# Softmax and linear attention on one core: the last queries of a group scaled one step later, the set-up work put into other slots

## The chip, the cores and the metric

One core of one Trainium2 chip runs the whole program. The metric is the device time of one execution in microseconds, as the median of several runs. The host only lays the inputs out in memory.

## The reference, cut to what matters

The input x is 4 x 2048 x 512 (batch, tokens, features). It is normalised over the features, and two branches read the result: causal linear attention with 16 heads of 32, and an attention block of 16 heads over two sequences of 1024 tokens whose head outputs are weighted by a router. In the call at hand the second branch sees all of x, so its softmax runs over 2048 keys. Cut to what is computed:

```python
xn = layernorm(x)
# branch 1: q, k = elu(xn @ wq) + 1, elu(xn @ wk) + 1;  v = xn @ wv; one scan over the tokens
S_kv = S_kv + k_t v_t^T;  z = z + k_t
out1 = ((q_t S_kv) / (q_t z + 1e-6)) @ wo
# branch 2
q, k, v = heads(xn @ Wq.T + bq), heads(xn @ Wk.T + bk), heads(xn @ Wv.T + bv)
q_scaled = (q / norm(q) + query_embedding) * softplus(temperature)
h = softmax(q_scaled k^T / sqrt(32)) v
gates = top-3 router over h and a shared share;  out2 = (h * gates.sum()) @ Wp.T + bp
return x + out1 + out2
```

## The kernel before, in words

The 16 heads make four groups of four heads, each 128 columns wide. With four batches there are 16 pairs of batch and head group, and each pair has four blocks of 512 tokens: 64 blocks in all, four to a pair. Below, "group" is such a pair. Products of TensorE are made in pairs of f16 parts (a high part and the low rest), so every weight, every normalised x and every scaled query is split in two: ScalarE rounds the high part, VectorE subtracts it.

The program has three stretches. The first, the set-up, loads 16 tiles of x, normalises and turns them, squares the weights to find bounds for the f16 scales, and computes the softplus of the temperatures. The loop over tiles is written out for every engine: VectorE's `for i in range(TT + 3)` (from line 1720) takes the statistics of tile i, normalises tile i - 1 and keeps the low part of tile i - 3, and at fixed i it also does `temps` (line 1577, at `TEMPS_AT`) and `norms_of` (line 1597, at `NORMS_OF`); ScalarE's `for t in range(TT)` keeps the high part of tile t and at `SQUARES_AT` squares one group's 128 x 3072 weights with `square_w` (line 815); TensorE turns the tiles and sums the squares with `norms` (line 1116) two tiles behind.

The second stretch is four steps, s = -4 to -1, that only prepare. The third is 64 steps, s = 0 to 63, each of 16 slots kt. In step s the engines attend block s (a slot takes one tile of 128 keys: `score` on TensorE, `exps` on ScalarE, the sum of the exponentials `add_up` on VectorE, `weigh` on TensorE), prepare block s + 4 (six projections, scaling of queries and keys, the linear attention's products), finish the linear attention of block s + 3 and the softmax of block s - 1, normalise one more tile of x, and project finished outputs. What belongs to which slot is written out by hand in a `step` function of each engine (SyncE from line 617, ScalarE from line 997, TensorE from line 1353, VectorE from line 1968). Each engine works strictly in that order; semaphores join the engines.

The queries of block n are made so: projected in step n - 4 (or in the slot before, for the first blocks), their norms taken, one over the norm spread over the partitions through memory by SyncE (`rq`, slot 7); then VectorE multiplies (`scale_q`, line 1805), ScalarE rounds (`split_q`, line 899), VectorE subtracts (`split_q`, line 1810). For the first three blocks of a group this happens in slot 2 of the following step: `deferred(s - 1)` names the block. For the last block of a group (n % 4 == 3) it happens in slots 11, 12 and 13 of the same step. VectorE's slot 12 also has `phi_q` (line 1841), on which TensorE's `key_query` waits, and its slot 13 `add_o` (line 1921), whose result frees the PSUM bank that `key_query` writes.

Between groups each engine reads a flag and branches to the usual or to a wide path (a rescan of the maxima). Only the usual one is taken here. ScalarE and TensorE keep all four steps of the group in either path; VectorE's usual path only has three semaphore increments and jumps on to the four steps. TensorE waits at the branch for the low parts of all four blocks' queries.

In steps -4, -3 and -2 the raw weights of groups 1, 2 and 3 are split, six pieces of 128 x 512 each, at the slots `SPLITS`; in slot 15 SyncE stores both parts to memory (`store_weights`, line 586). The output weights are split at `SPLITS_WOP`. SyncE issues nearly all transfers from one queue in program order: each step's slot 11 and 13 store the newest tile of x, load x of the block after next, and load the next raw tile (`load_x`, line 489), whose statistics VectorE takes in slot 1 of the following step (`tile_stats`, line 1678).

Of the kernel before, what the change touches and what calls it, by code (L numbers as in the profile page):

```python
# [17 lines left out]
KC = D // P  # L18
# [55 lines left out]
def deferred(s):  # L74

    n = prepared(s)
    return n if n is not None and n % NB < NB - 1 else None
# [136 lines left out]
def build(nc, x_d, w6_d, wop_d, wg_d, bqkv_d, bp_d, bg_d, temp_d, qe_d, out_d):  # L214
# [10 lines left out]
    with ExitStack() as ctx:  # L225
# [210 lines left out]
        SPLITS, SPLITS_WOP = (3, 4, 6, 9, 12, 14), ((-3, 15), (-2, 15), (-1, 3), (-1, 4))  # L436
# [8 lines left out]
        NORMS_AT, TEMPS_AT, SQUARES_AT, NORMS_OF = 15, (8, 10, 12), (2, 4, 6, 8), (8, 10, 12, 14)  # L445
# [15 lines left out]
        def _(sp):  # L461
# [150 lines left out]
            for s in range(FIRST, LAST):  # L612
# [6 lines left out]
                for kt in range(TT):  # L619
# [68 lines left out]
                    if kt == TT - 1 and split_group(s) is not None:  # L688
                        store_weights(split_group(s))
# [117 lines left out]
        def _(act):  # L807
# [7 lines left out]
            def square_w(g):  # L815
                act.wait_ge(wraw_in[g], 16)
                if g >= 2:
                    act.wait_ge(n2_done, g - 1)
                s_.activation(wsq[g % 2][:], w_raw[g][:], ACT.Square).then_inc(wsq_ready, 1)
# [40 lines left out]
            for t in range(TT):  # L860
                keep_x(t, (X0, X1, X2)[t % 3])
                if t == 7:
                    act.wait_ge(temp_ready, 1)
                    s_.activation(tnt[:], tnt[:], ACT.Exp).then_inc(act_const, 1)
                if t == 9:
                    act.wait_ge(temp_ready, 2)
                    s_.activation(tnt[:], tnt[:], ACT.Ln).then_inc(act_const, 1)
                if t in SQUARES_AT:
                    square_w(SQUARES_AT.index(t))
# [127 lines left out]
            def step(s, wide):  # L997
# [6 lines left out]
                for kt in range(TT):  # L1004
# [14 lines left out]
                    if kt == 2 and deferred(s - 1) is not None:  # L1019
                        split_q(deferred(s - 1))  # L1020
# [35 lines left out]
                    if kt == 12 and n is not None and deferred(s) is None:  # L1056
                        split_q(n)
# [37 lines left out]
            for ig in range(NIG):  # L1095
                nc.switch_bb(f"act_wide{ig}", parent=home)
                for h in range(HG):
# [14 lines left out]
        def _(pe):  # L1112
# [34 lines left out]
            for t in range(TT):  # L1147
                if t >= 3:
                    pe.wait_ge(xlo_kept, t - 2)
                turn_x(t, (X0, X1, X2)[t % 3])  # L1150
                if t - 2 in SQUARES_AT:
                    norms(SQUARES_AT.index(t - 2))
# [357 lines left out]
            for ig in range(NIG):  # L1510
                pe.wait_ge(qlo_done, (ig + 1) * NB)
# [21 lines left out]
            for ig in range(NIG):  # L1533
                nc.switch_bb(f"pe_wide{ig}", parent=home)

                pe.wait_ge(exped, ig * NQ * TT * 2)
# [21 lines left out]
        def _(dve):  # L1558
            v_ = nc.vector

            def linker(sem_):

                count = [0]
# [7 lines left out]
            link = linker(dve_link)  # L1571
# [396 lines left out]
            def step(s):  # L1968
                n, p, mp, t = prepared(s), trailing(s), ended(s), norm_tile(s)
                lag = 1 if no_output(s) else 0  # L1970
                for kt in range(TT):
# [21 lines left out]
                    if kt == 2:  # L1993
# [4 lines left out]
                        if deferred(s - 1) is not None:  # L1998
# [28 lines left out]
                    if kt == 2 and deferred(s - 1) is not None:  # L2027
# [47 lines left out]
            home = nc.cur_bb  # L2075
            for s in range(FIRST, 0):
                step(s)
            for ig in range(NIG):
# [35 lines left out]
            for ig in range(NIG):  # L2114
                nc.switch_bb(f"dve_wide{ig}", parent=home)
                g = ig % NG
                for h in range(HG):
                    with dve.Fori(0, TT) as r:
# [12 lines left out]
                        v_.tensor_copy(mrow[h * HD:h * HD + 2, bass.ds(r * P, P)], X1[0:2, 0:P]).then_inc(scan_row, 1)  # L2131
                dve.br(f"dve_next{ig}")
# [34 lines left out]
```

## Time and profile before

| | us |
|---|---|
| median of 3 runs (lowest, highest) | 3768.28 (3767.91, 3770.21) |
| the profiled execution, its time | 3771.89 |
| its span, first to last instruction | 3770.1 |
| TensorE busy in the span | 3657.0 |
| VectorE busy | 3359.8 |
| ScalarE busy | 2704.5 |
| GpSimd busy | 667.0 |

The set-up ends at about 71 us, the four preparing steps at about 195 us, the 64 attending steps fill the rest. Times of rows are microseconds from the start of the span. In rows PE is TensorE's matmul, PEld its weight load, DVE VectorE, ACT ScalarE, POOL GpSimd, SP SyncE; L1808 is line 1808 of the kernel.

### The profile page before, as it was taken

How to read it: one execution, taken by the hardware profiler on the slowest of the kernel's cores; microseconds unless marked ns; L12 is line 12 of the kernel's file. 1: busy time of each engine (PE TensorE's matmuls, PEld its weight loads, DVE VectorE, ACT ScalarE, POOL GpSimd, SP SyncE). 2: the span in 40 equal slices, each digit the busy share in tenths (PEclk: the TensorE clock that was granted, in tenths of full speed). 3: DMA queues.
4: the chain of work that ended last, by engine and by line, in shares of the span. 5: the costliest groups of instructions: out<-in, count | busy, mean ns of one | idle time of the engine just before them, and what ended most of it. 6: DMA issues, size and time to landing. Idle time of an engine off the chain costs nothing.

```text
span 3770.1 us, 147046 instructions
## 1 busy us (share of the span) xinstructions
PE 3657.0 (97%) x65560; PEld 1715.3 (45%) x65560; DVE 3359.8 (89%) x3512; ACT 2704.5 (72%) x2681; POOL 667.0 (18%) x277
## 2 busy tenths in 40 slices
PE   5899999999999999999999999999999999999999
PEld 3644444444444444444444444444444444444333
DVE  7689999999999999998999989999888888988997
ACT  4477787777777777777777777777777777777663
POOL 4111111111121221121121221221011010010121
PEclk8899999999999999999999999999999999999999
DMA  6422333222333333333432433433222222322233
GB/s 229 135 67 67 77 70 79 61 75 66 101 72 92 94 79 100 79 94 85 95 90 73 114 72 87 101 75 98 65 78 79 76 77 61 97 61 66 76 94 107
DMA packets 414321, 326.29 MB, mean 87 GB/s; under 512 B 210328, under 2 KB 362360, under 8 KB 413044
## 3 DMA queue, kind: packets, MB, share of 16 engines
q1 hardware_dynamic: 412964, 308.43, 31.7%
q8 instruction: 519, 8.50, 1.0%
q10 hardware_dynamic: 720, 8.39, 0.5%
q14 instruction: 118, 0.97, 0.1%
HBM read 228.64 MB, written 75.48 MB: 81 GB/s over the span
## 4 chain that ended last, share of the span: by engine, by line
PE 84%; DVE 6%; ACT 5%; issue 4%; DMA 1%; SPq 0%; DVEq 0%; ACTq 0%; POOL 0%; POOLq 0%
PE ps L1166 32%; PE ps L1349 23%; PE ps L1335 18%; ACT prob L990 4%; PE ps L1250 3%; DVE acc L1904 2%; PE ps L1279 2%; PE ps L1213 2%; PE ps L1273 1%; PE ps L1295 1%; DMA et<-in_qe 1%; PE ps L1316 0%; DVE zc L1850 0%; PE ps L1259 0%; ACT r L934 0%
## 5 line engine op out<-in xcount | busy, mean ns | idle before, releaser
L990 ACT ACTIVATE prob<-ps 128x2048 f32<-128x2048 f32 x1024 | 1925.2, 1880 | 635.7 <-PE ps L1335 633.8
L1904 DVE TENSOR_TENSOR acc<-acc,prob 128x2048 f32<-128x2048 f32 x896 | 2077.4, 2319 | 28.3 <-ACT prob L990 7.5
L1349 PE MATMUL ps<-prob,v 128*32 128x512 f32 x8192 | 1091.0, 605 | 0.0
L1335 PE MATMUL ps<-q_hi,k_hi 32*128 32x512 f16 x4096 | 419.6, 384 | 32.5 <-ACT prob L990 26.3
L1166 PE MATMUL ps<-x_hi,w_hi 128*32 128x512 f16 x4096 | 443.8, 385 | 3.4 <-DVE w_lo L1666 2.4
L1166 PE MATMUL ps<-x_lo,w_hi 128*32 128x512 f16 x4096 | 442.9, 384 | 0.0
L1166 PE MATMUL ps<-x_hi,w_lo 128*32 128x512 f16 x4096 | 442.0, 384 | 0.0
L1335 PE MATMUL ps<-q_hi,k_lo 32*128 32x512 f16 x4096 | 408.6, 374 | 0.6 <-issue 0.4
L1335 PE MATMUL ps<-q_lo,k_hi 32*128 32x512 f16 x4096 | 408.6, 374 | 0.0
L798 POOL TENSOR_TENSOR rn<-ss,minus_half 128x16 f32<-128x16 f32 x64 | 232.9, 3639 | 822.2 <-ACT ss L892 822.2
L1349 PEld LDWEIGHTS ps<-prob,v 128*32 128x32 f32 x8192 | 161.1, 108 | 433.3 <-issue 433.0
L751 POOL TENSOR_TENSOR rstd<-rstd_in,minus_half 128x1 f32<-128x1 f32 x64 | 78.0, 1219 | 1572.7 <-DVE rstd_in L1685 1572.7
L1166 PE MATMUL ps<-wop_hi,fin 128*32 128x512 f16 x4096 | 349.5, 382 | 2.1 <-DVE y L1925 2.1
L1166 PE MATMUL ps<-w_lo,x_hi 128*32 128x256 f16 x4096 | 305.0, 273 | 1.4 <-issue 1.4
L1166 PE MATMUL ps<-w_hi,x_hi 128*32 128x256 f16 x4096 | 305.2, 273 | 1.1 <-ACT k L909 0.9
L1166 PE MATMUL ps<-w_hi,x_lo 128*32 128x256 f16 x4096 | 305.0, 273 | 0.6 <-issue 0.6
L1335 PEld LDWEIGHTS ps<-q_hi,k_hi 32*128 32x128 f16 x4096 | 107.4, 91 | 379.4 <-ACT prob L990 252.7
L774 POOL TENSOR_TENSOR y<-y,bp 128x512 f32<-128x512 f32 x64 | 177.5, 2778 | 287.1 <-DMA y<-in_x 287.1
L765 POOL TENSOR_TENSOR xsum<-xsum,xn_hi 128x512 f32<-128x512 f32 x45 | 146.9, 3264 | 360.6 <-ACT xn_hi L858 360.6
L1166 PE MATMUL ps<-wop_lo,fin 128*32 128x512 f16 x2048 | 204.9, 382 | 0.0
L1166 PEld LDWEIGHTS ps<-x_hi,w_hi 128*32 128x32 f16 x4096 | 135.2, 98 | 145.3 <-issue 82.5
L1166 PEld LDWEIGHTS ps<-x_lo,w_hi 128*32 128x32 f16 x4096 | 135.1, 98 | 144.5 <-issue 83.7
(270 smaller groups left out, 4439.0 us busy)
## 6 DMA issues: line engine op xcount, KB each, us to landing
x_hi<-xhi_scratch SPq DMA_DIRECT2D x62, 512.0 KB, 4.2
x_lo<-xlo_scratch SPq DMA_DIRECT2D x62, 512.0 KB, 5.1
x_in<-in_x SPq DMA_DIRECT2D x64, 256.0 KB, 5.3
rq<-rq_scratch SPq DMA_DIRECT2D x64, 256.0 KB
rdl<-rdl_scratch SPq DMA_DIRECT2D x64, 256.0 KB
y<-in_x SPq DMA_DIRECT2D x64, 256.0 KB, 6.1
out<-y SPq DMA_DIRECT2D x64, 256.0 KB, 5.9
rden<-rden_scratch SPq DMA_DIRECT2D x63, 256.0 KB
```

The lines of the kernel that those rows point to most:

```text
L751: g_.tensor_tensor(rstd[:, i], rstd_in[:, i], minus_half[:, 0:1], ALU.pow).then_inc(ln_pow, 1)
L765: g_.tensor_tensor(xsum[:], xsum[:], xn_hi[:], ALU.add).then_inc(x_summed, 1)
L774: g_.tensor_tensor(y[i][:], y[i][:], bp[:], ALU.add).then_inc(y_biased, 1)
L798: g_.tensor_tensor(rn[:], ss[:], minus_half[:], ALU.pow).then_inc(rn_done, 1)
L990: s_.activation(prob[i % 3][:], ps[:, 0:HG, :], ACT.Exp, bias=-SHIFT, scale=inv_c[:, g:g + 1] if wide else 1.0 / CQK).then_inc(exped, 2)
L1166: last = t_.matmul(dst[tile, :], lhsT[:, tile], rhs, start=start, stop=stop)
L1213: last = t_.matmul(bk[rows32(h), :], ones_v[:], acc[:, h, :], start=True, stop=True)
L1250: last = t_.matmul(to[h % 2][:, cols128(j)], phkT[rows32(h), cols128(j)], phqT[rows32(h), cols128(j)], start=True, stop=True)
L1279: last = t_.matmul(X1[rows32(h), cols128(j)], st[rows32(h), i % NST, :], phqT[rows32(h), cols128(j)], start=False, stop=True, skip_group_c ...
L1335: last = t_.matmul(bank[h], kk[rows32(h), cols128(kt)], qq[rows32(h), :], start=(kk is kh and qq is qh), stop=(kk is kl and not wide))
L1349: last = t_.matmul(bank[OUT][rows32(h), :], v[m // NB % 2][:, kt, rows32(h)], prob[i % 3][:, h, :], start=(kt == 0), stop=(kt == TT - 1))
L1904: v_.tensor_tensor(acc[:], acc[:], prob[i % 3][:], ALU.add).then_inc(summed, 1)
```

## The change

- Queries: `deferred(s)` now names every block, so the last block of a group is scaled and split in slot 2 of the following step, which is the first of the next group. The slots 11, 12 and 13 lose these operations. TensorE waits at the branch for three of the four low parts, and for the last one in front of the first scores of that block, three steps later. As the step after the branch now begins with work on the old group, VectorE's first step of a group moves into its usual path (ahead of the jump), and the wide path gets a copy of it, with the scaling done ahead of the rescan.
- Weight splits: slots 2, 3, 4, 6, 7, 8 in place of 3, 4, 6, 9, 12, 14; the first two output weight pieces in slot 9 in place of 15; SyncE's store of both parts in slot 9 in place of 15.
- Squares of weights: two halves, at tiles 2 to 9, one per tile, in place of one whole at tiles 2, 4, 6, 8; TensorE's sums follow the second half.
- Temperatures: VectorE's parts at i = 10, 12, 14 in place of 8, 10, 12; ScalarE's exponential and logarithm two tiles later.

```diff
 def deferred(s):
-    n = prepared(s)
-    return n if n is not None and n % NB < NB - 1 else None
+    return prepared(s)
...
-        SPLITS, SPLITS_WOP = (3, 4, 6, 9, 12, 14), ((-3, 15), (-2, 15), (-1, 3), (-1, 4))
+        SPLITS, SPLITS_WOP = (2, 3, 4, 6, 7, 8), ((-3, 9), (-2, 9), (-1, 3), (-1, 4))
...
-        NORMS_AT, TEMPS_AT, SQUARES_AT, NORMS_OF = 15, (8, 10, 12), (2, 4, 6, 8), (8, 10, 12, 14)
+        NORMS_AT, TEMPS_AT, SQUARES_AT, NORMS_OF = 15, (10, 12, 14), (2, 3, 4, 5, 6, 7, 8, 9), (8, 10, 12, 14)
...
-                    if kt == TT - 1 and split_group(s) is not None:
+                    if kt == 9 and split_group(s) is not None:
                         store_weights(split_group(s))
...
-            def square_w(g):
+            def square_w(g, i):
...
-                s_.activation(wsq[g % 2][:], w_raw[g][:], ACT.Square).then_inc(wsq_ready, 1)
+                ks = slice(i * KC // 2, (i + 1) * KC // 2)
+                ins = s_.activation(wsq[g % 2][:, ks], w_raw[g][:, ks], ACT.Square)
+                if i:
+                    ins.then_inc(wsq_ready, 1)
...
-                    if kt == 2 and deferred(s - 1) is not None:
+                    if kt == 2 and deferred(s - 1) is not None and not (wide and s % NB == 0):
                         split_q(deferred(s - 1))
...
-                    if kt == 12 and n is not None and deferred(s) is None:
-                        split_q(n)
...
                 pe.wait_ge(exped, 2 * i)
+                if kt == 0 and m % NB == NB - 1:
+                    pe.wait_ge(qlo_done, m + 1)
...
-                pe.wait_ge(qlo_done, (ig + 1) * NB)
+                pe.wait_ge(qlo_done, (ig + 1) * NB - 1)
...
-                    if kt == 11 and n is not None and deferred(s) is None:
-                        scale_q(n)
...
-                    if kt == 13 and n is not None and deferred(s) is None:
-                        split_q(n)
...
+                links_at.append(links[0])
+                step(ig * NQ)
                 dve.br(f"dve_next{ig}")
                 nc.switch_bb(f"dve_next{ig}", parent=home)
-                for s in range(ig * NQ, (ig + 1) * NQ):
+                for s in range(ig * NQ + 1, (ig + 1) * NQ):
                     step(s)
...
```

## Rows read from the trace of the kernel before

**Rows 1.** The page: shares of the chain that ended last, by engine.

```profile
PE 84%; DVE 6%; ACT 5%; issue 4%; DMA 1%; SPq 0%; DVEq 0%; ACTq 0%; POOL 0%; POOLq 0%
```

**Rows 2.** Windows, one per step, s = 19, 20, 21: length, busy (count), clock, DMA.

```profile
1207.59:1264.43 56.84, 56.02 (x1018) 26.15 (x1014) 55.07 (x67) 42.38 (x44) 11.94 (x4) 1.00 0.41 105
1264.43:1320.39 55.96, 55.86 (x1013) 25.94 (x1009) 50.05 (x43) 41.02 (x40) 13.02 (x4) 1.00 0.32 78
1320.39:1376.33 55.94, 55.84 (x1013) 25.98 (x1009) 51.58 (x47) 41.63 (x42) 10.84 (x4) 1.00 0.31 74
```

**Rows 3.** Waits over the whole span: who waited for whom, us, times, longest.

```profile
PE ps L1250 <- DVE y L1925: 5.6, 8, 1.1
...
PE ps L1250 <- DVE phqT L1844: 3.8, 5, 2.5
...
PE ps L1166 <- issue: 2.3, 4, 1.0
```

**Rows 4.** Timeline of steps 19 and 20, VectorE, then TensorE: start, length, operation, idle before.

```profile
1250.13 0.69 DVE L1808 TENSOR_TENSOR qb<-qb,rq 128x512 f32<-128x512 f32 x1
...
1254.26 0.74 DVE L1925 SCALAR_TENSOR_TENSOR y<-ps,u_o,y 128x512 f32<-128x512 f32 x1
...
1257.12 0.74 DVE L1814 SCALAR_TENSOR_TENSOR q_lo<-qb,c,q_hi 128x512 f16<-128x512 f32 x1
...
1270.86 2.29 DVE L1901 TENSOR_TENSOR acc<-prob,prob 128x2048 f32<-128x2048 f32 x1 [0.70 <-PE ps L1213]
...
1255.15 0.94 PE L1250 MATMUL ps<-phqT,phkT 32*128 32x128 f32 x12 [0.80 <-DVE y L1925]
```

**Rows 5.** Timeline of step -1: ScalarE, VectorE, TensorE.

```profile
186.74 0.68 ACT L934 ACTIVATE r<-ps,u_w 128x512 f32<-128x512 f32 x1
...
189.62 0.69 DVE L1808 TENSOR_TENSOR qb<-qb,rq 128x512 f32<-128x512 f32 x1 [2.90 <-DMA rq<-rq_scratch]
190.23 0.68 DVE L1844 SCALAR_TENSOR_TENSOR phqT<-e,r 128x512 f32<-128x512 f32 x1
...
190.97 1.16 PE L1250 MATMUL ps<-phqT,phkT 32*128 32x128 f32 x16 [2.55 <-DVE phqT L1844]
```

**Rows 6.** Timeline of the set-up, ScalarE and VectorE.

```profile
18.80 2.76 ACT L819 ACTIVATE wsq<-w_raw 128x3072 bf16<-128x3072 f32 x1 [3.62 <-DMA w_raw<-in_w]
...
22.09 0.69 DVE L1694 TENSOR_TENSOR x_lo<-ps,x_hi 128x512 f16<-128x512 f32 x1 [1.58 <-ACT x_hi L852]
...
24.15 0.68 DVE L1694 TENSOR_TENSOR x_lo<-ps,x_hi 128x512 f16<-128x512 f32 x1
...
29.06 0.17 DVE L1581 TENSOR_SCALAR tnt<-temp 128x16 f32<-128x16 f32 x1 [2.17 <-DMA et<-in_qe]
```

**Rows 7.** Timeline where step -3 ends and -2 begins: VectorE, TensorE.

```profile
129.53 1.28 DVE L1671 SCALAR_TENSOR_TENSOR wop_lo<-wop_raw,s_o,wop_hi 128x1024 f16<-128x1024 f32 x1
130.72 1.21 DVE L1863 TENSOR_TENSOR am<-ps,causal 128x1024 f32<-128x1024 f32 x1
...
132.15 0.39 PE L1224 MATMUL ps<-ident,dl 128*16 128x128 f32 x1 [2.71 <-DVE dl L1879]
```

**Rows 8.** Timeline late in step -4: VectorE, TensorE.

```profile
92.46 0.68 DVE L1839 SCALAR_TENSOR_TENSOR phkT<-e,r 128x512 f32<-128x512 f32 x1
...
93.29 0.63 PE L1295 MATMUL ps<-ident,phkT 128*128 128x128 f32 x4 [1.66 <-DVE phkT L1839]
```

**Rows 9.** SyncE's issues in step -2, VectorE's first use in -1, landing of L495.

```profile
155.88 0.54 SPq L495 DMA_DIRECT2D x_in<-in_x  x1
...
163.50 0.68 DVE L1683 BATCH_NORM_STATS2 stats<-x_in 128x6 f32<-128x512 f32 x1
...
DMA to landing us min/median/max: 4.2/5.3/6.6
```

**Rows 10.** Windows around the start of step -2, columns as in rows 2.

```profile
130.00:135.00 5.00, 2.85 (x29) 1.31 (x33) 4.83 (x16) 0.00 (x0) 0.29 (x1) 0.56 0.52 214
135.00:140.00 5.00, 5.00 (x109) 3.11 (x105) 2.33 (x4) 2.38 (x4) 3.72 (x2) 0.76 0.06 19
```

More of the change, by code:

```diff
@@ L861, in _ @@
                 keep_x(t, (X0, X1, X2)[t % 3])
-                if t == 7:
+                if t == 9:
                     act.wait_ge(temp_ready, 1)
                     s_.activation(tnt[:], tnt[:], ACT.Exp).then_inc(act_const, 1)
-                if t == 9:
+                if t == 11:
                     act.wait_ge(temp_ready, 2)
@@ L868, in _ @@
                 if t in SQUARES_AT:
-                    square_w(SQUARES_AT.index(t))
+                    square_w(*divmod(SQUARES_AT.index(t), 2))
             act.wait_ge(scales_ready, 1)
@@ L1096, in _ @@
                 nc.switch_bb(f"act_wide{ig}", parent=home)
+                split_q((ig + 1) * NB - 1)
                 for h in range(HG):
@@ L1150, in _ @@
                 turn_x(t, (X0, X1, X2)[t % 3])
-                if t - 2 in SQUARES_AT:
-                    norms(SQUARES_AT.index(t - 2))
+                if t - 2 in SQUARES_AT[1::2]:
+                    norms(SQUARES_AT.index(t - 2) // 2)
             pe.wait_ge(xlo_kept, TT)
@@ L1534, in _ @@
                 nc.switch_bb(f"pe_wide{ig}", parent=home)
+                pe.wait_ge(qlo_done, (ig + 1) * NB)
                 pe.wait_ge(exped, ig * NQ * TT * 2)
@@ L1559, in _, with linker @@
             v_ = nc.vector
-            def linker(sem_):
-                count = [0]
+            def linker(sem_, count):
                 def linked(ins):
@@ L1569, in linker @@
                 return linked
-            link = linker(dve_link)
+            links = [0]
+            link = linker(dve_link, links)
             def power_of_two(dst, src):
@@ L1966, in gate_gains, with step @@
                 dve.wait_ge(gain_ready, f + 1)
-            def step(s):
+            def step(s, scanned=False):
                 n, p, mp, t = prepared(s), trailing(s), ended(s), norm_tile(s)
@@ L1997, in step @@
                             gate_gains(gate_block(s - 1))
-                        if deferred(s - 1) is not None:
+                        if deferred(s - 1) is not None and not scanned:
                             scale_q(deferred(s - 1))
@@ L2026, in step @@
                         add_up(s, kt - 1)
-                    if kt == 2 and deferred(s - 1) is not None:
+                    if kt == 2 and deferred(s - 1) is not None and not scanned:
                         split_q(deferred(s - 1))
@@ L2075, in _ @@
             home = nc.cur_bb
+            links_at = []
             for s in range(FIRST, 0):
@@ L2116, in _ @@
                 g = ig % NG
+                scale_q((ig + 1) * NB - 1)
+                split_q((ig + 1) * NB - 1)
                 for h in range(HG):
@@ L2131, in _ @@
                         v_.tensor_copy(mrow[h * HD:h * HD + 2, bass.ds(r * P, P)], X1[0:2, 0:P]).then_inc(scan_row, 1)
+                links[0] = links_at[ig]
+                step(ig * NQ, True)
                 dve.br(f"dve_next{ig}")
```

## The prediction

> **What bounds the kernel now.** I read the chain of waits first, then windows by step, then the list of waits, and last the timelines around the places that the change touches.
>
> The chain is 84% TensorE, 6% VectorE, 5% ScalarE [rows 1]. The reader is to see that TensorE sets the pace and that only a wait of TensorE is worth time. The windows say where it waits. Step 21 has 55.84 us of TensorE work in 55.94 us and step 20 has 55.86 in 55.96: nothing to gain. Step 19, the last of its group, has 56.02 in 56.84, and VectorE is busy for 55.07 of it, against 50.05 in the step that follows [rows 2]. So in a group's last step VectorE is the engine that arrives late. The list of waits names the place: `key_query` (L1250) waits for `add_o` (L1925) 8 times, 5.6 us in all, and for `phi_q` (L1844) 5 times, 3.8 us in all [rows 3]. In the list of instructions behind these two rows the first wait is 0.80 us in steps 19, 23, 31, 35 and 39, 0.22 us in 27 and 43, and 1.15 us in 59; the second is 0.33 us in steps 3, 7 and 15, 0.30 us in step -4 and 2.55 us in step -1. The rest of the change lies in the first 195 us, where no attention covers anything and waits of VectorE and ScalarE count too.
>
> **Last queries, attending steps.** In step 19 `scale_q` runs on VectorE at 1250.13, ahead of `add_o` at 1254.26, and TensorE starts `key_query` at 1255.15 after 0.80 us of idling [rows 4]. `scale_q` lasts 0.69 us, but the next operation starts 0.61 us behind its start (189.62 to 190.23, rows 5), so that is what it holds VectorE. VectorE has no gap up to `add_o`, so without `scale_q` the bank is free 0.6 us earlier. That gives min(wait, 0.6) a time: 5 x 0.60 + 2 x 0.22 + 0.60 = 4.0 us, and 3 x 0.33 = 1.0 us for the waits on `phi_q`, which stands behind `scale_q` too. With waits too short for that list, 0.3 us in all, the term is 5.3 us. What is late next is `add_o` still, by 0.2 us, then nothing: TensorE's own work. `split_q` at 1257.12 (0.74 us) also goes, but nobody waits behind it here.
>
> The same 0.6 + 0.7 = 1.3 us come back in slot 2 of the next step. Step 20 has 50.05 us of VectorE work in 55.96, so it goes to about 51.4, where step 21, which already does this for its own block, has 51.58 and no wait of TensorE [rows 2]. Part of it falls into the 0.70 us that VectorE idles ahead of 1270.86 [rows 4]. ScalarE's `split_q` moves along, at 41 of 56 us busy. If that cover failed, the cost would be at most what is moved, 1.3 us a group, 21 us in all; I take 0, since the nearest row, step 21, shows it done at 0. The added wait of TensorE at `score` of a last block looks at a result three steps old: 0. Range of this term: 0 to 6 us, less that failure, which is a rival below.
>
> **Last queries, step -1.** VectorE reaches `scale_q` of block 3 and stands 2.90 us for `rq` to land; `phi_q` runs behind it at 190.23, although its input was ready at 186.74 + 0.68 = 187.42. TensorE waits 2.55 us for `phi_q` and starts at 190.97 [rows 5]. With `scale_q` gone `phi_q` ends by 188.1, before TensorE is free (190.97 - 2.55 = 188.42). So the 2.55 us go, and about 0.25 us more, as the following mask no longer stands behind `split_q`: 2.8 us. The transfer of `rq` is then used after the branch and has 10 us. From 1.5 us (if the pieces behind are held by something that I don't see) to 5 us (if the clock gains too, see below).
>
> **Set-up.** VectorE is the pacemaker here: it idles 1.58 us at 22.09, for a tile that ScalarE keeps only after a whole square of 2.76 us, and 2.17 us at 29.06, for the table `et` [rows 6]. VectorE takes 24.15 - 22.09 = 2.06 us a tile, so with temperatures two tiles, 4.1 us, later the second wait goes entirely. With halves of 1.4 us ScalarE returns to the tiles 1.4 us earlier, and then spends on a tile a half and a copy (0.68 us for L934 of the same size, rows 5), 2.1 us, near VectorE's own; I charge 0.6 us for jitter between the two. 1.58 + 2.17 - 0.6 = 3.1 us. From 0.8 (ScalarE paces at 2.3 us for eight tiles and the tables are as late as now) to 3.75.
>
> **Step -4.** The pieces of slots 9 and 12 now stand in slots 7 and 8. In slot 7 VectorE has its long scaling of constants, and the `phk` result that TensorE waits 1.66 us for comes right behind it, at 92.46 [rows 8]. Two weight splits, each like the 0.74 us of `q_lo` (the same operation and size, rows 4) and overlapping a little, now lie between: -1.3 us. From -2 to 0.
>
> **Ends of steps -3 and -2.** At the end of step -3 VectorE does a weight split and an output weight piece of 1.28 us right before the mask at 130.72, and TensorE waits 2.71 us for the value behind the mask [rows 7]; step -2 ends the same way, with the same 2.71. With these moved to slots 8 and 9, where VectorE idles, the mask starts about 1.28 + 0.7, and with the earlier end of the mask before it 2.2 us earlier. The store of split weights, moved with them, now goes ahead of SyncE's loads in slots 11 and 13. The raw tile is issued at 155.88, lands at most 6.6 us later (162.5), and is used at 163.50: 1.0 us to spare [rows 9], less 2.2 us of earlier need, less the time behind the stores (2 x 6 x 128 x 512 f16, 1.6 MB, 7 us at the 214 GB/s of rows 10, most of which is the time that SyncE now leaves unused; I take up to 2 us). So VectorE waits for x about 1 to 3 us at the start of steps -2 and -1; its gaps in these steps (busy 2.33 of 5 us right behind, rows 10) take most of that.
>
> Row and rule on the clock: in the 5 us around that wait the granted clock is 0.56, in the next 5 us 0.76, with TensorE busy for 2.85 and 5.00 us [rows 10]; that is 2.85 x 0.44 + 5.00 x 0.24 = 2.5 us of work lost at 1.2 instead of 2.4 GHz. If the clock falls again, about as early as now, half of the earlier 1.1 us of work is at the low level, and 2.2 becomes 1.7 us a step end. I take 1.7 and charge 0.25 each for x: 2 x 1.45 = 2.9 us. From -2 (x waits 3 us uncovered, twice) to +9.4 (2.2 + 2.5, twice). The Trainium skill (TensorE: Matmul & The Clock Gate, "What's actually happening") says that an idle TensorE drops to 1.2 GHz and sustained work lifts it to 2.4; the trace agrees in its sense, and by that rule the shorter wait would keep the clock up, which is the upper rival below.
>
> **Sum.** 5.3 + 2.8 + 3.1 - 1.3 + 2.9 = 12.8 us. The profiled execution took 3771.89 us, 3.6 above the median of the runs. 12.8 from it gives 3759.1; from the median 3768.28, 3755.5. I predict 3755.5.
>
> **Rivals.**
>
> *The clock stays up* at the two ends: +2 x 2.5 us, so 17.8 us less, 3750.5. For it: the wait that precedes the fall shrinks from 2.71 to about 0.5 us. Against: around it TensorE does very small products, and in step -4 the clock fell without such a wait. 0.15.
>
> *The stores ahead of the loads cost what the splits give.* VectorE waits about 3 us for x in steps -3, -2 and -1, TensorE with it for 2 of these: 12.8 - 6 = 7, so 3761. For it: the margin of 1.0 us. Against: VectorE's gaps behind. 0.16.
>
> *VectorE's work comes back in the next step*, so that the 5.3 us in the attending steps don't show: the move does not do what it says. 12.8 - 5.3 = 7.5, 3761. For it: VectorE is busy 89 to 92% there. Against: step 21. 0.06.
>
> *The jump costs a refetch.* VectorE's jump out of the usual path moves from directly behind the branch to the end of a whole step. If the engine then has to fetch instructions anew, it stands still, and TensorE behind it. TensorE shows such stalls of its own ("issue"), up to 1.0 us [rows 3]. Two of these a group would be 32 us over 16 groups: 12.8 - 32, so 3787, slower. It decides from 12.8 / 16 = 0.80 us of TensorE time a group. Against: ScalarE and TensorE already have this form (four steps, then the jump), and the chain holds 0% of ACTq and DVEq [rows 1]. The Trainium skill (Runtime: NRT & Kernel Launch, "Instruction fetch mechanics") has the rule that a taken branch out of the fetched stretch stalls for a transfer; here the target directly follows in the code, so by it nothing should be lost. 0.04.
>
> **Chances and range.** The forecast has 0.59, with 3748 to 3761 as its own range (gain 7.5 to 20). Wandering of TensorE's issue stalls by a few us is in that. The four rivals have 0.15, 0.16, 0.06, 0.04. The range 3745 to 3764 takes in the first three with their own scatter and leaves out the jump and extremes of either side. 0.2%, about 7.5 us, is what a measurement of this kernel can tell from no change; faster by that is a time under 3760.7. Forecast and clock together give 0.74, less 0.07 for the forecast's own upper edge, plus a little of the second and third rival: 0.70. Same 0.25, slower 0.05.
>
> **What would show it.** Right: in groups' last steps of the changed kernel about 0.7 us less where step 19 stands now, and `key_query`'s wait for `add_o` at 0.1 us; the next step unchanged within 0.1; no wait of VectorE for `rq`; no wait for `et` in the set-up; at the ends of steps -3 and -2 a wait of TensorE under 1 us. Wrong: `key_query` waiting as long for `add_o`; first steps of a group longer; waits of VectorE for x of over 2 us in steps -3 to 0; a gap of VectorE at each end of a group's first step.

## The result, and the profile after

The changed kernel takes 3752.01 us (median of 6 runs, 3748.02 to 3755.22), the kernel before beside it 3768.81 (6 runs). The ratio is 0.9957, 95% interval 0.9947 to 0.9967, so 12 to 20 us less. The forecast was 12.8 us less and a time of 3755.5. Measured once more beside the experiments, the changed kernel took 3756.17 us, ratio 0.9967 [0.9954, 0.9979]. By their medians the gain is 16.8 and 12.5 us. Single terms of 2 or 3 us are therefore taken from profiles, step by step, and from several profiles where they hold the same work.

The profiled execution took 3749.19 us with a span of 3747.4 us, against 3771.89 and 3770.1 before: 22.7 us less, more than the medians differ. Counted from the first `exps` of step 0, 13.4 us of it lie before step 0 (197.15 to 183.73), 0.9 in step 0, 9.5 in steps 1 to 62, and the last step is 1.1 us longer.

The page's chain has the same order as in [rows 1], with one point less for VectorE and for "issue":

```profile
PE 85%; ACT 5%; DVE 5%; issue 3%; DMA 1%; SPq 0%; ACTq 0%; DVEq 0%; POOL 0%; POOLq 0%
```

Windows of steps 19, 20 and 21 of the changed kernel, columns as in [rows 2]:

```profile
1190.42:1246.67 56.25, 56.03 (x1018) 26.13 (x1014) 54.25 (x65) 41.78 (x43) 11.94 (x4) 1.00 0.41 106
1246.67:1302.64 55.97, 55.87 (x1013) 25.93 (x1009) 51.14 (x45) 41.62 (x42) 10.85 (x4) 1.00 0.31 78
1302.64:1358.58 55.94, 55.84 (x1013) 25.98 (x1009) 51.60 (x47) 41.62 (x42) 10.85 (x4) 1.00 0.30 74
```

Step 19 has two VectorE instructions fewer (x65 for x67), 0.82 us less of VectorE work, and is 0.60 us shorter with the same TensorE work. Step 20 has them instead (x45 for x43) and keeps its length: 55.97 for 55.96.

TensorE's waits, columns as in [rows 3], and the places in steps 19 and 20 that answer to [rows 4]:

```profile
PE ps L1251 <- DVE y L1928: 1.6, 6, 0.6
...
PE ps L1167 <- issue: 1.3, 3, 0.9
...
PE ps L1251 <- DVE am L1866: 1.0, 1, 1.0
```

```profile
1236.50 0.74 DVE L1928 SCALAR_TENSOR_TENSOR y<-ps,u_o,y 128x512 f32<-128x512 f32 x1
...
1237.39 0.94 PE L1251 MATMUL ps<-phqT,phkT 32*128 32x128 f32 x12 [0.20 <-DVE y L1928]
...
1252.33 0.67 DVE L1811 TENSOR_TENSOR qb<-qb,rq 128x512 f32<-128x512 f32 x1
```

`key_query`'s wait for `add_o` is down from 5.6 to 1.6 us; in step 19 it is 0.20 us, the 0.2 that the prediction's working left as late next (its list of signs has 0.1). The wait for `phi_q` has gone from the list. `scale_q` now stands at 1252.33, in the next step, in front of a sum that had slack.

The set-up, answering to [rows 6], and TensorE's first product of the key projection, which stood at 71.48 before and now starts 3.27 us earlier:

```profile
18.20 1.48 ACT L819 ACTIVATE wsq<-w_raw 128x1536 bf16<-128x1536 f32 x1 [3.69 <-DMA w_raw<-in_w]
...
20.20 0.69 DVE L1697 TENSOR_TENSOR x_lo<-ps,x_hi 128x512 f16<-128x512 f32 x1 [0.36 <-ACT x_hi L854]
...
30.17 1.04 DVE L1584 TENSOR_SCALAR tnt<-temp 128x16 f32<-128x16 f32 x1
...
68.21 0.62 PE L1167 MATMUL ps<-x_hi,w_hi 128*32 128x512 f16 x4 [1.15 <-DVE kshift L1714]
```

VectorE's wait of 1.58 us is 0.36, and the one of 2.17 us for `et` is gone.

Late in step -4, answering to [rows 8]: two splits now stand right before `phkT`, and TensorE's wait for it has grown from 1.66 to 2.98 us.

```profile
88.25 1.41 DVE L1669 SCALAR_TENSOR_TENSOR ws_lo<-w_raw,s_w,ws_hi 128x512 f16<-128x512 f32 x2
89.58 0.69 DVE L1842 SCALAR_TENSOR_TENSOR phkT<-e,r 128x512 f32<-128x512 f32 x1
...
90.41 0.63 PE L1296 MATMUL ps<-ident,phkT 128*128 128x128 f32 x4 [2.98 <-DVE phkT L1842]
```

Step -1, answering to [rows 5]: `phi_q` follows `r` at once (177.71 + 0.68 = 178.39), and TensorE starts `key_query` without the 2.55 us of idling.

```profile
177.71 0.68 ACT L936 ACTIVATE r<-ps,u_w 128x512 f32<-128x512 f32 x1
178.42 0.69 DVE L1847 SCALAR_TENSOR_TENSOR phqT<-e,r 128x512 f32<-128x512 f32 x1 [0.74 <-ACT r L936]
...
179.32 1.16 PE L1251 MATMUL ps<-phqT,phkT 32*128 32x128 f32 x16
```

The ends of steps -3 and -2, VectorE's first use of x in steps -2, -1 and 0, answering to [rows 7, 9], and what follows from the wait in step -1:

```profile
126.00 0.39 PE L1225 MATMUL ps<-ident,dl 128*16 128x128 f32 x1 [1.12 <-DVE dl L1882]
154.12 0.39 PE L1225 MATMUL ps<-ident,dl 128*16 128x128 f32 x1 [1.04 <-DVE dl L1882]
...
129.64 0.69 DVE L1686 BATCH_NORM_STATS2 stats<-x_in 128x6 f32<-128x512 f32 x1 [2.18 <-DMA x_in<-in_x]
...
159.48 0.69 DVE L1686 BATCH_NORM_STATS2 stats<-x_in 128x6 f32<-128x512 f32 x1 [4.70 <-DMA x_in<-in_x]
...
189.26 0.70 DVE L1686 BATCH_NORM_STATS2 stats<-x_in 128x6 f32<-128x512 f32 x1 [4.37 <-DMA x_in<-in_x]
...
161.48 0.72 ACT L905 ACTIVATE q_hi<-qb,c 128x512 f16<-128x512 f32 x1 [8.16 <-DVE qb L1811]
162.92 0.29 PE L1167 MATMUL ps<-w_hi,x_hi 128*32 128x256 f16 x4 [1.27 <-ACT k L911]
```

TensorE's waits of 2.71 us are 1.12 and 1.04; in exchange VectorE waits 2.2 to 4.7 us for x, where it waited 0 in the first two places and 0.35 us in the third before. Part of that reaches TensorE: behind the late statistics VectorE scales the queries late, ScalarE waits 8.16 us for them with its copy of the keys (`k`) queued behind, and TensorE waits 1.27 us for `k`. In step -2 the same wait is 0.83 us. Before, TensorE had no wait for `k` in these two steps.

Last, windows from `turn_dl` (the product of [rows 7] that waits for `dl`, early in each step) to `turn_dl` (steps -3 and -2) and from there to the first `exps` of step 0 (step -1): first the kernel before, then the changed one. Columns: window, length, busy time with count of PE, PEld, DVE, ACT, POOL, granted clock, DMA share, GB/s.

```profile
101.34:132.15 30.81, 25.30 (x585) 19.79 (x586) 19.98 (x38) 15.21 (x29) 5.22 (x3) 0.89 0.44 144
132.15:162.92 30.77, 25.26 (x586) 19.79 (x586) 19.83 (x37) 15.21 (x29) 5.22 (x3) 0.89 0.41 128
162.92:197.15 34.23, 26.95 (x526) 17.88 (x530) 18.39 (x36) 12.12 (x23) 5.75 (x3) 0.80 0.47 141
```

```profile
98.86:126.00 27.14, 23.85 (x586) 19.32 (x586) 20.04 (x38) 15.15 (x29) 5.35 (x3) 0.94 0.42 135
126.00:154.12 28.12, 24.07 (x585) 19.54 (x586) 19.91 (x37) 14.94 (x29) 5.22 (x3) 0.92 0.41 132
154.12:183.73 29.61, 23.65 (x526) 16.31 (x530) 16.52 (x32) 11.08 (x21) 5.76 (x3) 0.91 0.51 137
```

This is the table to read twice. The three stages are 10.9 us shorter. Length minus PE's busy time is TensorE's idle time: 18.3 us before, 13.3 after, 5.0 less. The other 5.9 us are in PE's busy time, 77.5 to 71.6 us for the same count of products, and the column of the granted clock says why: 0.89, 0.89, 0.80 became 0.94, 0.92, 0.91. The prediction's sum had 2.9 + 2.8 us for these stages and counted nothing for the clock but a loss.

### The profile page after: what moved, and what is told of

It reads as the page before. It is cut to its first block, busy times and chain, and to the rows that moved or that the text cites. A ratio compares the mean times of both kernels' runs of the same rounds, so it can differ in the third digit from the quotient of the medians.

```text
span 3747.4 us, 147068 instructions
## 1 busy us (share of the span) xinstructions
PE 3647.5 (97%) x65560; PEld 1712.3 (46%) x65560; DVE 3363.3 (90%) x3512; ACT 2704.2 (72%) x2685; POOL 638.3 (17%) x277
## 4 chain that ended last, share of the span: by engine, by line
PE 85%; ACT 5%; DVE 5%; issue 3%; DMA 1%; SPq 0%; ACTq 0%; DVEq 0%; POOL 0%; POOLq 0%
PE ps L1167 32%; PE ps L1352 23%; PE ps L1338 19%; ACT prob L992 4%; PE ps L1251 3%; DVE acc L1907 2%; PE ps L1280 2%; PE ps L1214 2%; PE ps L1274 1%; PE ps L1296 1%; DMA x_in<-in_x 0%; PE ps L1317 0%; PE ps L1260 0%; PE ps L1291 0%; ACT r L936 0%
## 5 line engine op out<-in xcount | busy, mean ns | idle before, releaser
L797 POOL TENSOR_TENSOR rn<-ss,minus_half 128x16 f32<-128x16 f32 x64 | 200.5, 3133 | 821.0 <-ACT ss L894 821.0
```

What stands on the lines that cost most here:

```text
L797: g_.tensor_tensor(rn[:], ss[:], minus_half[:], ALU.pow).then_inc(rn_done, 1)
```

## The experiments

The questions, in the order in which they were asked: does each part give what its term says; do the stores ahead of the loads cost; is the clock a cause or only a companion; does the jump cost; and does it matter where the last queries go.

### One part at a time

`e1_queries` is the changed kernel with the splits and the set-up as before, so only the last queries are moved:

```diff
-        SPLITS, SPLITS_WOP = (2, 3, 4, 6, 7, 8), ((-3, 9), (-2, 9), (-1, 3), (-1, 4))
+        SPLITS, SPLITS_WOP = (3, 4, 6, 9, 12, 14), ((-3, 15), (-2, 15), (-1, 3), (-1, 4))
...
-                    if kt == 9 and split_group(s) is not None:
+                    if kt == TT - 1 and split_group(s) is not None:
...
-        NORMS_AT, TEMPS_AT, SQUARES_AT, NORMS_OF = 15, (10, 12, 14), (2, 3, 4, 5, 6, 7, 8, 9), (8, 10, 12, 14)
+        NORMS_AT, TEMPS_AT, SQUARES_AT, NORMS_OF = 15, (8, 10, 12), (2, 4, 6, 8), (8, 10, 12, 14)
...
```

> The moved queries alone. Theory (VectorE's scale_q no longer stands ahead of add_o and phi_q): each last step of a group 0.6 us shorter from step 19 on and 0.3 to 0.4 us in steps 3 to 15, the following steps unchanged within 0.1 us, step -1 shorter by 2.8 us, up to 5 with the clock; start of step 0 at 192 to 194.5 us instead of 197.15; in all 9 to 13 us less. Rival (the moved work comes back in the following step): steps 4, 8, 20, 24 and so on longer by 0.3 to 1.3 us, and the total falls by 3 to 5 us only.

Measured: 3757.8 us (6 runs) against 3769.26, ratio 0.997 [0.9958, 0.9982], 11.5 us less. Steps 19, 23, 31, 35 and 39 are 0.60 us shorter each, steps 3, 7, 11 and 15 0.41, the ends of groups together 5.8 us; step -1 goes from 34.23 to 30.15 us, TensorE's idle time in it from 7.3 to 4.7 us. So the moved queries alone are two thirds or more of the whole, in both places that the prediction named.

`e2_splits` is the kernel before with only the weight splits, output pieces and store in their new slots:

```diff
-        SPLITS, SPLITS_WOP = (3, 4, 6, 9, 12, 14), ((-3, 15), (-2, 15), (-1, 3), (-1, 4))
+        SPLITS, SPLITS_WOP = (2, 3, 4, 6, 7, 8), ((-3, 9), (-2, 9), (-1, 3), (-1, 4))
...
-                    if kt == TT - 1 and split_group(s) is not None:
+                    if kt == 9 and split_group(s) is not None:
```

> The weight splits, the two output pieces and the store of weights alone. Theory (work of VectorE taken from ahead of the mask at the ends of steps -3 and -2): TensorE's waits of 2.71 us at both ends fall to about 1.1 us, step -4 longer by 0.8 to 1.3 us, the start of step 0 earlier by 2 us without the clock and by 5 with it. The attending steps unchanged within scatter. In all 2 to 6 us less. Rival (the stores ahead of SyncE's loads of x cost it): VectorE waits over 1 us for x at the starts of steps -3 to 0, and the start of step 0 is less than 1 us earlier.

Measured: 3768.12 us (11 runs), ratio 0.9997 [0.9988, 1.0006]: no change. Its steps -3 and -2 are as short as those of the changed kernel, and `turn_dl` after them comes at 158.15 instead of 162.92, 4.8 us earlier. Step 0 starts at 194.38, 2.8 us earlier: step -1 gives 2.0 us back. What is left is too little for the medians, whose interval goes from 4.5 us less to 2.3 us more. VectorE's waits for x are there as in the rival (2.50 and 4.32 us in steps -2 and -1). In VectorE's and TensorE's timeline of this kernel, and in its window of step -1:

```profile
186.15 0.69 DVE L1808 TENSOR_TENSOR qb<-qb,rq 128x512 f32<-128x512 f32 x1 [4.81 <-DMA rq<-rq_scratch]
...
187.50 2.08 PE L1250 MATMUL ps<-phqT,phkT 32*128 32x128 f32 x16 [4.46 <-DVE phqT L1844]
```

```profile
158.15:194.38 36.23, 26.26 (x526) 18.24 (x530) 18.54 (x36) 11.77 (x22) 5.76 (x3) 0.78 0.55 152
```

`rq` lands 3.5 us earlier (186.15 for 189.62), the work in front of it 5 us earlier, so VectorE stands 4.81 us for it instead of 2.90, TensorE 4.46 us for `phi_q` instead of 2.55, and step -1 is 36.23 us long instead of 34.23. With the last queries moved as well this loss is not there: the changed kernel and `e1_queries`, which differ in splits and set-up, take 29.61 and 30.15 us for step -1. So in the profiles the splits gain more once the last queries no longer stand in that queue; no pair of medians shows it by itself.

`e3_setup` is the kernel before with only the squares in halves and the later temperatures:

```diff
-        NORMS_AT, TEMPS_AT, SQUARES_AT, NORMS_OF = 15, (8, 10, 12), (2, 4, 6, 8), (8, 10, 12, 14)
+        NORMS_AT, TEMPS_AT, SQUARES_AT, NORMS_OF = 15, (10, 12, 14), (2, 3, 4, 5, 6, 7, 8, 9), (8, 10, 12, 14)
...
```

> Squares in halves and temperatures two tiles later alone. Theory (VectorE idles 1.58 us for ScalarE's whole square and 2.17 us for the table): the first key projection starts 3.1 to 3.4 us earlier, and so does step 0; in all 3 us less. Rival (the 10 and more us that ScalarE and VectorE later wait on each other swallow it, or the clock's stretches, which don't move with the kernel, take it back): step 0 less than 1.5 us earlier.

Measured: 3765.54 us (11 runs), ratio 0.9991 [0.9982, 1.0], 3.7 us less at the median and at the edge of what can be told; in its profile the first key projection starts at 68.72 instead of 71.48, 2.8 us earlier, and the ends of groups are as before.

The three medians add to 11.5 + 1.1 + 3.7 = 16.3 us, which the whole, at 12.5 and 16.8, does not contradict.

### The store behind the loads again

`e4_store15` is the changed kernel with the store of split weights back in slot 15:

```diff
-                    if kt == 9 and split_group(s) is not None:
+                    if kt == TT - 1 and split_group(s) is not None:
```

> The changed kernel with SyncE's store of split weights back in slot 15. Theory (the store's place matters little, since what VectorE waits for x is covered by its own gaps): start of step 0 at 183.7 us within 1 us, time as the changed kernel, 17 us below the kernel before. Rival (the stores ahead of the loads of x cost time): VectorE's waits for x at the starts of steps -2 to 0 are gone, and step 0 starts 1 to 3 us earlier than at 183.73.

Measured: 3752.56 us (5 runs), the same as the changed kernel's 3752.01. The waits move rather than go. VectorE's wait for x in step -2 goes from 2.18 us to none, in step -1 from 4.70 to 1.27, in step 0 from 4.37 to 2.97. TensorE's waits for `k`, 0.83 and 1.27 us, are gone, and step -2 is 27.47 us long instead of 28.12. In step -1 the transfer of `rdl`, which VectorE needs for the operation just ahead of `kmx`, is now behind the store in SyncE's queue (SyncE issues nothing from 151.3 to 160.6), VectorE waits 2.35 us for it, and TensorE's wait for `kmx`, 2.46 us in the changed kernel, is 3.92 us:

```profile
170.46 0.28 PE L1286 MATMUL ps<-ident,rns 128*16 128x128 f32 x1 [3.92 <-DVE kmx L1829]
```

Step 0 starts at 186.44 in this profile, later than either the theory or the rival had it: the granted clock of step -1 is 0.82 for 0.91, in a stage that takes 29.68 us at 0.91 in `e10_after` and 31.66 us at 0.82 in `e7_jump`, with the same work. So the early store does delay the loads, and TensorE pays about 2 us for it in steps -2 and -1; moving the store back saves these and costs 1.5 us of them in another wait. That it costs what the splits give, 6 us, is refuted.

### Work that nobody reads, put into the waits

`e5_fill` tells whether the clock is a cause. It is the kernel before, with every dependency as it was, and 10 products of 128x512 whose result nobody reads ahead of each of three waits of TensorE: the two of 2.71 us at the ends of steps -3 and -2, and the 2.55 us in step -1.

```diff
+            def fill():
+                for i in range(10):
+                    t_.matmul(bank[OUT], mone[:], mrow[:, 0:512], start=True, stop=True)
...
                         sum_q(n)
+                        if s in (-2, -1):
+                            fill()
...
                         key_values(n)
+                        if s == -1:
+                            fill()
                         pe.wait_ge(phq_done, n + 1)
```

> The kernel before with three times ten products of 128 x 512 whose result nobody reads, put into TensorE's waits: behind the sum of query squares in steps -2 and -1 and ahead of the wait for phi_q in step -1. No dependency is changed. Theory (the waits cost twice, once as idle time and once as a fall of the granted clock behind them): the clock in the 10 us behind each wait is above 0.9 instead of 0.66 and 0.69, and step 0 starts 4 to 7 us before 197.15. Rival (the clock falls for other reasons, the very small products around the step ends): step 0 within 1 us of 197.15, or later.

Measured: 3760.41 us (11 runs) against 3768.76, ratio 0.998 [0.9971, 0.9989]: 30 products more, and 8.4 us less. TensorE's timeline where step -3 ends, and the windows of steps -2 and -1:

```profile
129.60 2.33 PE L1247 MATMUL ps<-mrow,mone 128*128 128x512 f16 x10
132.38 0.28 PE L1224 MATMUL ps<-ident,dl 128*16 128x128 f32 x1 [0.45 <-DVE dl L1887]
```

```profile
132.38:161.75 29.37, 26.57 (x595) 20.32 (x595) 20.86 (x41) 14.99 (x29) 5.22 (x3) 0.94 0.47 152
161.75:191.31 29.56, 24.88 (x537) 17.25 (x540) 16.68 (x31) 11.97 (x22) 5.75 (x3) 0.94 0.51 136
```

`dl` is as late as before (132.38 for 132.15). Yet in the 10 us behind `turn_dl` in step -2 the clock is 1.00, where it was 0.74 before, the granted clock of step -2 is 0.94 for 0.89 and of step -1 0.94 for 0.80, and step 0 starts at 191.31 instead of 197.15, 5.8 us earlier. So these waits cost their length and then the slow stretch behind them, and the second part is worth 5.8 us for the three together. The medians' 8.4 us, interval 4.1 to 10.9, hold more than that; in this profile the last step, far from the added products, is 3.7 us shorter too. The Trainium skill (TensorE: Matmul & The Clock Gate, "What's actually happening") says that an idle TensorE falls to 1.2 GHz and that sustained work brings 2.4 back; these windows agree in sense, the granted clock of step -1 rising from 0.80 to 0.94 with nothing changed but what TensorE does while it waits.

### The jump

`e7_jump` is the changed kernel with all four steps of a group in VectorE's usual path, and in its other path too, so that the jump lies behind a group and not behind a step:

```diff
                 links_at.append(links[0])
-                step(ig * NQ)
+                for s in range(ig * NQ, (ig + 1) * NQ):
+                    step(s)
                 dve.br(f"dve_next{ig}")
...
-                step(ig * NQ, True)
+                for s in range(ig * NQ, (ig + 1) * NQ):
+                    step(s, s == ig * NQ)
                 dve.br(f"dve_next{ig}")
```

> The changed kernel with all four steps of a group in VectorE's usual path, so that the jump stands at the end of the group, as on ScalarE and TensorE. Theory (a jump to what follows costs nothing): every attending step within 0.1 us of the changed kernel, apart from those in which TensorE's own issue stalls, and the time within 3 us of it. Rival (the jump costs a refetch): the second step of each group, and the one after the branch, differ by 0.3 us or more.

Measured: 3754.58 us (5 runs), ratio 0.996 [0.9946, 0.9973], between the changed kernel's two medians. The ends of groups gain 6.4 us together, against 7.0 and 6.4 in the changed kernel's two profiles. Steps 5, 9, 13, 21, 25 and 33, each the second of its group, take 52.22 to 52.23 and 55.93 to 55.94 us in both kernels. The jump costs nothing that can be measured. TensorE's stalls without a releaser ("issue") come up in both kernels, up to 0.9 us in one and 1.0 in the other, and move steps 17, 18, 24, 28, 29 and some later ones by up to 1.2 us against the profile before, whatever was changed.

### The queries later in the same step

`e8_slots` asks whether a later slot would have done, without the next step and without the branch. It is the kernel before with `scale_q` in slot 14, ScalarE's half of `split_q` in 14, VectorE's in 15, and TensorE's wait for the result at its first use.

```diff
-                    if kt == 11 and n is not None and deferred(s) is None:
+                    if kt == 14 and n is not None and deferred(s) is None:
                         scale_q(n)
...
-                    if kt == 13 and n is not None and deferred(s) is None:
+                    if kt == 15 and n is not None and deferred(s) is None:
                         split_q(n)
```

> The kernel before with the last queries still made in the same step, but behind add_o: VectorE's scaling in slot 14 instead of 11, ScalarE's part in 14 instead of 12, VectorE's split in 15 instead of 13; TensorE waits for the last low part at its first use instead of at the branch, as in the changed kernel. Theory (only the place ahead of add_o and phi_q mattered): the last steps of groups are as short as in the changed kernel (56.24 and 52.26 us) although VectorE does as much in them as before. Rival (it is the amount of VectorE's work in the step that mattered): they stay above 56.5 and 52.5.

Measured: 3772.35 us (11 runs), ratio 1.0012 [1.0003, 1.0021]: slower by 3.6 us. Step -1 gains as in the change (34.23 to 30.28), and in step 19 `key_query` waits 0.20 us as in the change. Yet step 19 is 56.54 us long, between the 56.84 of before and the 56.24 of the change: removing the wait gave half of what it gives there, so the theory did not come true there, the rival's number (above 56.5) is met, and what took the other 0.3 us was not followed up. And the ends of groups lose 5.4 us together, steps 3, 7, 11 and 15 alone 9.0. ScalarE's and TensorE's timelines in step 3 show it:

```profile
400.57 0.72 ACT L903 ACTIVATE q_hi<-qb,c 128x512 f16<-128x512 f32 x1 [2.89 <-DVE qb L1811]
401.20 0.27 ACT L944 ACTIVATE dl<-ps,eps 128x16 f32<-128x16 f32 x1
401.36 1.86 ACT L990 ACTIVATE prob<-ps 128x2048 f32<-128x2048 f32 x1
...
403.28 0.61 PE L1337 MATMUL ps<-q_hi,k_hi 32*128 32x512 f16 x4 [2.62 <-ACT prob L990]
```

ScalarE stands 2.89 us for VectorE's `scale_q` with an exponential behind it, and TensorE then 2.62 us for that exponential. So a wait of an engine with slack is not free when something urgent is queued behind it.

### Beyond the change

`e6_best` takes what the traces above point to: in step -4 the splits and the store go back to their old slots, the last two output pieces go from slots 3 and 4 to 6 and 7, and ahead of step 0 SyncE loads x in slot 4, before the stores.

```diff
+        def splits(s):
+            return (2, 3, 4, 6, 9, 12) if s == FIRST else (2, 3, 4, 6, 7, 8)
...
-        SPLITS, SPLITS_WOP = (2, 3, 4, 6, 7, 8), ((-3, 9), (-2, 9), (-1, 3), (-1, 4))
+        SPLITS_WOP = ((-3, 9), (-2, 9), (-1, 6), (-1, 7))
...
+                    if kt == 4 and t is not None and s < 0:
+                        load_x(t + 1)
```

> The changed kernel with three edits: the splits of step -4 at slots 2, 3, 4, 6, 9, 12 with the store in slot 15 (two of them behind phk again), the last two output weight pieces of step -1 in slots 6 and 7 in place of 3 and 4, and the load of the next raw tile in slot 4 instead of 13 in the steps before 0, ahead of the stores. Theory: step -4 0.8 to 1.3 us shorter, no wait of VectorE for x in steps -3 to 0 and so TensorE's waits for ScalarE's k of 0.8 and 1.3 us gone, TensorE's wait for kmx in step -1 at 1.5 instead of 2.46 us; step 0 starts at 179 to 181 us instead of 183.73, the time is 2 to 5 us below that of the changed kernel. Rival (these waits are covered or come back as others): step 0 within 1 us of 183.73.

Measured: 3745.5 us (5 runs), ratio 0.9937 [0.9924, 0.9951], against 3754.58 for `e7_jump` in the same set: 9.1 us less, where 2 to 5 below the changed kernel were expected. Which of the three edits gave how much was not taken apart. The waits for x are gone, the one for `kmx` is 0.95 us, step -4 is 42.0 us long instead of 42.9. But the clock of step -1 is still 0.88:

```profile
98.93:126.34 27.41, 24.12 (x585) 19.35 (x585) 20.03 (x38) 15.15 (x29) 5.22 (x3) 0.94 0.47 150
126.34:153.71 27.37, 24.09 (x585) 19.54 (x586) 19.90 (x37) 15.15 (x29) 5.23 (x3) 0.94 0.43 133
153.71:180.86 27.15, 24.02 (x526) 16.90 (x530) 15.95 (x34) 11.30 (x22) 5.18 (x3) 0.88 0.61 159
```

`e9_both` is `e6_best` with 3 to 7 unread products in each wait that is left in these steps:

```diff
                         sum_q(n)
+                        if FIRST < s < 0:
+                            fill(5)
...
+                            if s == FIRST:
+                                fill(7)
                             turn_phk(n)
...
+                        if s < 0:
+                            fill(5 if s == -1 else 3)
                         key_values(n)
```

> The better version of before (step -4's splits back behind phk, the two output pieces and the raw tile's load in other slots) with products of 128 x 512 whose result nobody reads put into TensorE's remaining waits of the preparing steps: seven ahead of the turn of phk in step -4, five behind the sum of query squares in steps -3 to -1, three (five in step -1) ahead of key_values. Theory (a wait of TensorE also costs a fall of the clock behind it): of the 20 us at the lower clock between 95 and 184 us at least half go, TensorE's busy time without the added products falls by 2 to 5 us, step 0 starts 1 to 4 us before 180.86 and the time is 1 to 4 us below 3745.5. Rival (with waits of only about 1 us left the products push work behind them, and the clock gives no more): step 0 starts at 181 us or later.

```profile
97.89:124.42 26.53, 25.00 (x595) 19.74 (x594) 18.96 (x32) 15.17 (x29) 5.23 (x3) 0.97 0.41 129
124.42:150.28 25.86, 24.32 (x594) 19.75 (x594) 19.29 (x37) 14.94 (x29) 5.22 (x3) 1.00 0.59 177
150.28:174.95 24.67, 22.14 (x532) 15.86 (x535) 15.38 (x32) 11.20 (x21) 5.18 (x3) 1.00 0.59 145
```

Measured: 3739.16 us (5 runs), ratio 0.9921 [0.9907, 0.9934], the fastest of all. Steps -2 and -1 run at the full clock, and step 0 starts at 174.95. 36 products that nobody reads give 6.3 us on top of `e6_best`, more than the 1 to 4 us expected; each is measured against about the same time before (3768.62 and 3768.76).

`e10_after` is the changed kernel, unchanged, in the same set:

> The changed kernel once more, on the same chip as the better version with filled waits, for the distance between the two: 17 us below the kernel before within 3, 6 to 10 us above the filled version if the theory holds, 5 to 8 if only the better slots count.

Measured: 3756.17 us (6 runs, 3752.51 to 3758.82). That is 12.5 us below the kernel before, where 14 to 20 were expected, and `e9_both` is 17.0 us below it, where at most 10 were expected.

## Why the prediction was right, and where its sum was off

The sign, the size and the places were right: 12.8 us were forecast and 12.5 and 16.8 measured. To see the terms through the scatter of single profiles, each stage is taken over several profiles in which its work is ordered the same way: before, `e1_queries`, `e3_setup` and `e8_slots` against after, `e7_jump` and `e10_after` (for step -1 only before and `e3_setup` on the first side; for the set-up `e3_setup` stands on the second side and `e2_splits` on the first).

| term | predicted | measured, mean against mean |
|---|---|---|
| set-up, to the first product of x and weights | 3.1 | 59.5 to 56.4: 3.1 |
| step -4, from there to `turn_dl` | -1.3 | 41.9 to 43.2: -1.3 |
| step -3 and its end | 1.45 | 30.3 to 27.3: 3.0 |
| step -2 and its end | 1.45 | 30.5 to 28.2: 2.3 |
| step -1 | 2.8 | 34.0 to 30.3: 3.7 |
| last steps of groups | 5.3 | 7.0, 6.4, 6.4; alone (`e1_queries`) 5.8 |

The last column adds to about 17.2 us, 4.4 more than the 12.8 forecast. For steps -3 to -1 the prediction had 6.7 us of TensorE's idle time (2 x 2.2 + 2.8, less 2 x 0.25) and a loss of 1.0 to the clock; in the means idle time fell by 5.0 us and PE's busy time by 4.1. So the idle time was put 1.7 us too high and the clock 5.1 too low. That the two errors have opposite signs, and that the sum lies so near to the lower of the two medians, is luck.

**Last queries, attending steps: right.** The 0.60 us a step came out to about a hundredth, what is left is the 0.20 us named, and the next step's length did not move (55.97 for 55.96). The term is about 1 us larger because steps 3, 7, 11 and 15 gave 1.5 us together instead of three times 0.33, because step 59 gave 0.87 instead of 0.60, and because steps 27 and 43 scatter (0.23 to 0.50 and 0.20 to 0.72 in three profiles).

**Step -1: the mechanism right, the size low.** The idling of 2.55 us went with `scale_q`: in `e1_queries`, where nothing else is moved here, TensorE's idle time in the step falls by 2.6 us. The further 0.25 us for the mask does not show; that wait stays at about 1 us. In the changed kernel the idle time falls by only 1.25 us in the means, since TensorE now waits 1.3 to 1.4 us for `k`. The other 2.5 of the 3.7 us are PE's busy time, that is the clock, which the prediction named only as the range's upper end. This mean hides two cases: the step takes 29.61 and 29.68 us at a clock of 0.91 in the changed kernel's two profiles, and 31.66 at 0.82 in `e7_jump`, with the same work.

**Set-up and step -4: right**, in place and in size; `e6_best` shows the loss in step -4 from the other side, since with the old slots there the step is back at 42.0.

**Ends of steps -3 and -2: this step failed in its size.** The prediction put it as "If the clock falls again, about as early as now, half of the earlier 1.1 us of work is at the low level, and 2.2 becomes 1.7 us a step end", less 0.25 for x. It took the clock as a tax on the gain. Over the same profiles the idle time of step -3 fell by 2.2 us, just the 2.2 worked out, and PE's busy time fell by 0.8 more, where a loss of 0.5 was booked; in step -2 the idle time fell by 1.5 and busy time by 0.9. The 0.7 us of idle time that step -2 kept fits the wait for x, by way of TensorE's wait for `k`: `e4_store15` takes both out of that step for 0.7 us. With the 1.3 us in step -1 that is about 2 us, where 2 x 0.25 was charged. `e5_fill` shows that the clock follows TensorE's waiting and is not only there at the same time.

**The rivals.** *The clock stays up* had 0.15 and 2.5 us at each of the two ends. It came half true, at the first end only: in the 10 us behind `turn_dl` the clock is 0.86 for 0.74 at the end of step -3, but 0.73 for 0.74 at the end of step -2, although the wait shrank there as much. Where VectorE does not wait so long for x it is 0.84 and 0.85 there (`e4_store15`, `e6_best`); why was not followed up. Over the whole stages it is 0.94 and 0.92 in place of 0.89. Only `e9_both` shows steps -2 and -1 at 1.00. *The stores cost what the splits give*: the waits of VectorE came, 2.2 to 4.7 us, over the 2 us that the prediction had named as a sign of being wrong, and TensorE pays about 2 us for them, not 6. The waits of 1.12 and 1.04 us at the two ends also miss the sign "under 1 us", by little. *VectorE's work comes back* and *the jump costs a refetch* are refuted by step 20 and by `e7_jump`. By the Trainium skill (Runtime: NRT & Kernel Launch, "Instruction fetch mechanics") a taken branch stalls when its target lies outside the stretch that has been fetched, so one to code that directly follows should lose nothing; `e7_jump`, 0.996 beside 0.9957 and 0.9967, agrees.

Not settled: of the 5.9 us of PE's busy time in the first pair of profiles, 4.1 us remain in the means, and which of the shorter waits gave how much of it was not taken apart.

## What to carry to other kernels

Where TensorE sets the pace, price a wait by the windows on both sides of it: its idle time, and PE's busy time at the granted clock behind it; an edit that shortens the wait can collect from both. When an instruction waits for a late input, look at what is queued behind it on its own engine before moving it: the same two operations gained 11.5 us in the next step and lost 3.6 three slots later. Take the parts singly: one that shows nothing alone (`e2_splits`) may hand part of its gain to a wait that another part removes.

## What the runs showed of the hardware that was not expected

Unread products in TensorE's waits make this kernel faster: the kernel before with 30 of them is 8.4 us faster, 5.8 us of it ahead of step 0 in the profile; `e6_best` with 36 of them is 6.3 us faster.

The same instructions in the same order take 29.8 to 30.8 us in step -3 in four profiles, with 24.3 to 25.3 us of PE's busy time: the clock's falls do not repeat exactly, so a single profile tells such a stage to 1 us only. The last step, which no experiment touched, took 93.2 to 98.3 us. Most of that spread goes with the clock: in the shortest (`e5_fill`) the granted clock is 1.00 and PE is busy for 86.0 us, in the other eleven profiles it is 0.96 to 0.98 and PE is busy for 87.4 to 89.6 us. Why the clock differs there was not followed up. In the changed kernel's two profiles the step takes 97.95 and 98.34 us, so it does not explain that these two executions lie 4.8 us apart; what is behind the 4 us between the two medians stays open.
